# Attention on TensorE: the side work at other places among the fills, and one 256-column mask product for two tiles of a bank

### What is the reference?

```python
h = _layernorm(x, axis=-1) * (1 + ca) + sa
x = x + ga * _L1_attn_ref(h, L1_attn_w_qkv, L1_attn_w_out, L1_attn_head_scales, L1_attn_head_dirs)
...
scores = jnp.einsum('bhqd,bhkd->bhqk', q, k) * SCALE
causal = jnp.tril(jnp.ones((Tx, Tx), dtype=bool))
scores = jnp.where(causal[None, None], scores, -jnp.inf)
q_proj = jnp.einsum('bhtd,hd->bht', q[..., :8], head_dirs)
k_proj = jnp.einsum('bhtd,hd->bht', k[..., :8], head_dirs)
geo_bias = q_proj[..., :, None] * k_proj[..., None, :]
scores = scores + head_scales[None, :, None, None] * geo_bias
attn = jax.nn.softmax(scores, axis=-1)
out = jnp.einsum('bhqk,bhkd->bhqd', attn, v)
out = jnp.transpose(out, (0, 2, 1, 3)).reshape(Bx, Tx, Cx)
return out @ w_out
```

### Which lines change?

The body of `pe_batch`, `dve_batch` and `act_batch` that placed the side work is replaced by `pe_side`, `dve_side` and `act_side`, called after each fill (h, f) in the place of after each head; many items move by one to three fills, the second value product moves from head 11 to head 6, and the banks of some items are swapped. The mask tiles become two copies wide. Fills of two tiles get one mask product of 256 columns, in `pe_scores` through a strided view of the bank (columns 0 to 127 and 384 to 511), in `pe_max` over 256 adjacent columns.

```diff
-        ident_b, mask_q, mask_k = (sb(n, [P, P], BF16) for n in ("ident_b", "mask_q", "mask_k"))
+        ident_b = sb("ident_b", [P, P], BF16)
+        mask_q, mask_k = (sb(n, [P, 2, P], BF16) for n in ("mask_q", "mask_k"))
...
-        PV_BANK = (SIDE_A, SIDE_A, SIDE_A, SIDE_B)
-        TOP_BANK = (SIDE_A, SIDE_B, SIDE_A, SIDE_A)
-        O_BANK = SIDE_B
+        PV_BANK = (SIDE_A, SIDE_A, SIDE_B, SIDE_B)
+        TOP_BANK = (SIDE_B, SIDE_B, SIDE_A, SIDE_A)
+        O_BANK = (SIDE_B, SIDE_B, SIDE_A, SIDE_B)
...
 # pe_max
                 pe.matmul(out, q_stack[0:STACK, h, qt * P:(qt + 1) * P], k_stack[0:STACK, h, 0:w],
-                          start=True, stop=True)
-                last = pe.matmul(bank(MAX_BANK[f])[:, col + w - P:col + w], ident_b[:, :], mask_q[:, :],
-                                 start=False, stop=True, skip_group_check=True)
+                          start=(col == 0), stop=True, skip_group_check=(col > 0))
+            n = len(MAX_TILES[f])
+            lo = MAX_TILES[f][0][0] * P
+            last = pe.matmul(bank(MAX_BANK[f])[:, lo:lo + n * P], ident_b[:, :], mask_q[:, 0:n, :].rearrange("p a n -> p (a n)"),
+                             start=False, stop=True, skip_group_check=True)
...
 # pe_scores
-                          q_stack[0:STACK + N_SHIFT, h, kt * P:T], start=True, stop=True)
-                last = pe.matmul(bank(bk)[:, col:col + P], ident_b[:, :], mask_k[:, :],
-                                 start=False, stop=True, skip_group_check=True)
+                          q_stack[0:STACK + N_SHIFT, h, kt * P:T], start=(col == 0), stop=True, skip_group_check=(col > 0))
+            n = 2 if f == 1 else 1
+            diagonal = bank(f).rearrange("p (a n) -> p a n", n=P)[:, 0:TT:TT - 1, :] if n == 2 else bank(f)[:, 0:P]
+            last = pe.matmul(diagonal, ident_b[:, :], mask_k[:, :, :] if n == 2 else mask_k[:, 0, :],
+                             start=False, stop=True, skip_group_check=True)
...
 # pe_batch: the side work at the ends of heads goes, and instead, after every fill:
+                    pe_side(pe, i, h, f, first, last, turn)
+
+        def pe_side(pe, i, h, f, first, last, turn):
+            at = (h, f)
+            if f == 1 and h % GROUP == 1 and not (last and h + GROUP > HEADS):
+                g = h // GROUP
+                if g:
+                    pe.wait_ge(*oe(i, g))
+                else:
+                    pe.wait_ge(*(neg(i, N_SHIFT) if first else oe(i - 1, NG)))
+                pe_turn_max(pe, *((i, g + 1) if g + 1 < NG else (i + 1, 0)))
+            if at == (0, 2) and not last:
+                pe.wait_ge(*hTl(i + 1, DK))
+                pe_qk(pe, 0)
+            if at == (2, 0) and not last:
+                pe.wait_ge(*neg(i, 2 * N_SHIFT))
+                pe_qk(pe, 1)
+            if at in ((2, 2), (3, 2)) and not last:
+                pe.wait_ge(*qr(i + 1, h - 1))
+                pe_qk(pe, h)
+            if at == (5, 2) and not first:
+                pe.wait_ge(*(neg(i, 2 * N_SHIFT) if last else qr(i + 1, 4)))
+                pe_turn_o(pe, i - 1, 3)
+            if at == (6, 0) and not last:
+                pe.wait_ge(*neg(i, 3 * N_SHIFT))
+                pe_values(pe, i + 1, (0,))
+            if at == (6, 2) and not last:
+                pe.wait_ge(*(qr(i + 1, 4) if first else on(i - 1, NG)))
+                pe_values(pe, i + 1, (1,))
+            if at == (7, 0) and not first:
+                pe.wait_ge(*on(i - 1, NG))
+                pe.wait_ge(*(neg(i, 3 * N_SHIFT) if last else ve(i + 1, 1)))
+                pe_turn_tok(pe, i - 1, 0)
+            if at == (7, 2) and not first:
+                if not last:
+                    pe.wait_ge(*ve(i + 1, 2))
+                pe_turn_tok(pe, i - 1, 1)
+            if at == (9, 0):
+                pe.wait_ge(*(ve(i + 1, 2) if first else yl(i - 1, 2)))
+                pe_turn_o(pe, i, 0)
+            if at == (10, 1) and not first:
+                pe.wait_ge(*on(i, 1))
+                pe_out(pe, i - 1, 0)
+            if at == (10, 2) and not first:
+                pe.wait_ge(*neg(i, 4 * N_SHIFT))
+                pe_out(pe, i - 1, 1)
+            if at == (11, 1):
+                pe.wait_ge(*(on(i, 1) if first else dl(i - 1, 1)))
+                pe_turn_o(pe, i, 1)
+            if at == (11, 2) and not first:
+                pe_turn_delta(pe, i - 1, 0)
+            if at == (12, 2) and turn:
+                pe.wait_ge(*(neg(i, 4 * N_SHIFT) if first else xs(i - 1, 1)))
+                pe_turn_ln(pe, i + 2, 1, SIDE_A)
+            if at == (13, 2) and turn:
+                pe.wait_ge(*hTf(i + 2, 1))
+                pe_turn_ln(pe, i + 2, 0, SIDE_A)
+            if at == (14, 0) and not first:
+                pe.wait_ge(*(oe(i, 3) if last else neg(i + 1, N_SHIFT)))
+                pe_turn_delta(pe, i - 1, 1)
+            if at == (14, 2):
+                pe.wait_ge(*(hTf(i + 2, DK) if turn else xs(i - 1, 1)))
+                pe_turn_o(pe, i, 2)
...
 # pe_pv_bank_free: the waits before the value products of groups 0 (head 4, last batch) and 2 (head 12)
-                pe.wait_ge(*(neg(i, N_SHIFT) if last else qr(i + 1, 3)))
+                pe.wait_ge(*(on(i - 1, 3) if last else qr(i + 1, 3)))
...
-                pe.wait_ge(*(neg(i, 4 * N_SHIFT) if first else xs(i - 1, 1)))
+                pe.wait_ge(*on(i, 2))
...
+        def dve_side(dve, i, at, first, last, norm):
+            RESTS, STATS = ((1, 2), (2, 2), (3, 1), (4, 1)), ((5, 0), (5, 2), (6, 1), (6, 2))
+            NORMS, LOWS = ((8, 2), (9, 0), (10, 0), (10, 1)), ((13, 2), (14, 2))
...
+            if at == (6, 0) and not first:
+                dve_normal(dve, i - 1, 3)
...
+            if at in ((7, 2), (8, 1)) and not first:
+                dve_o_lo(dve, i - 1, (at[0] - 7,))
...
+            if at == (9, 2):
+                dve_normal(dve, i, 0)
+            if at == (11, 2):
+                dve_normal(dve, i, 1)
+            if at == (12, 0) and not first:
+                dve_add(dve, i - 1, 0)
...
+            if at == (14, 1) and not first:
+                dve_add(dve, i - 1, 1)
+            if at == (15, 0):
+                dve_normal(dve, i, 2)
...
+        def act_side(act, i, at, first, last, turn):
+            PART1, PART2 = ((1, 0), (2, 1), (3, 0), (4, 0)), ((2, 0), (3, 1), (4, 1), (5, 0))
...
+            if at in ((6, 1), (7, 0)) and not last:
+                act_values(act, i + 1, (at[0] - 6,))
+            if at in ((7, 1), (8, 0)) and not first:
+                act_o_hi(act, i - 1, (at[0] - 7,))
+            if at in ((10, 2), (11, 0)) and not first:
+                act_delta(act, i - 1, at[0] - 10)
+            if at in ((13, 0), (14, 0)) and turn:
+                act_hT(act, i + 2, at[0] - 13, SIDE_A)
+            if at in ((13, 1), (14, 1)) and turn:
+                act_hT_hi(act, i + 2, at[0] - 13)
```

More of the change, by code:

```diff
@@ L1189, in pe_turn_o @@
             for n in range(TT):
-                last = pe.transpose(bank(O_BANK)[:, n * P:(n + 1) * P], oT[g % 2][:, n * P:(n + 1) * P], ident[:, :])
+                last = pe.transpose(bank(O_BANK[g])[:, n * P:(n + 1) * P], oT[g % 2][:, n * P:(n + 1) * P], ident[:, :])
             last.then_inc(otp.sem, 1)
         def pe_turn_tok(pe, b, f):
-            pe.wait_ge(*on(b, NG))
             for n in range(TT):
@@ L1228, in pe_batch @@
                 g = h // GROUP
-                after = (i, g + 1) if g + 1 < NG else (i + 1, 0)
                 for f in range(3):
@@ L1238, in pe_batch @@
                         pe_max(pe, i + 1, h + AHEAD - HEADS, f)
[L1239 to L1292, removed]
@@ L1293, in pe_batch @@
-                if h == 14 and turn:
-                    pe.wait_ge(*hTf(i + 2, 1))
-                    pe_turn_ln(pe, i + 2, 0, SIDE_A)
+                    pe_side(pe, i, h, f, first, last, turn)
[60 more added lines that the diff above has]
+                pe_turn_o(pe, i, 2)
@@ L1342, in _ @@
             pe_tail(pe, 7)
-            pe.wait_ge(w_const, 3)
+            pe.wait_ge(w_const, 5)
             pe_tail(pe, HALF_X)
@@ L1361, in _ @@
             b = NB - 1
-            pe.wait_ge(*on(b, 3))
+            pe.wait_ge(*xs(b - 1, 2))
             pe_pv(pe, b, NG - 1)
             pe_turn_o(pe, b, NG - 1)
+            pe.wait_ge(*on(b, NG))
             for f in range(DK):
@@ L1423, in dve_normal @@
         def dve_normal(dve, b, g):
-            src = bank(O_BANK).rearrange("p (q h c) -> p q h c", q=TT, h=GROUP)
+            src = bank(O_BANK[g]).rearrange("p (q h c) -> p q h c", q=TT, h=GROUP)
             dve.wait_ge(*otp(b, g + 1))
@@ L1477, in dve_batch @@
                         dve_neg_max(dve, *((i, g + 1) if g + 1 < NG else (i + 1, 0)))
[L1478 to L1503, removed]
+                    dve_side(dve, i, (h, f), first, last, norm)
+        def dve_side(dve, i, at, first, last, norm):
+            RESTS, STATS = ((1, 2), (2, 2), (3, 1), (4, 1)), ((5, 0), (5, 2), (6, 1), (6, 2))
```

(42 more changed lines are left out.)

### What does the profiler show before the change?

One profiled execution on the slowest core, in us unless ns is written; L12 is line 12 of the kernel. 1 busy time (PEld: TensorE's weight loads), 2 busy tenths in 40 slices (PEclk: granted clock), 3 DMA queues, 4 the chain that ended last, 5 costly groups with the idle time before them and its releaser, 6 DMA issues. The chain is left out here.

```text
span 2594.7 us, 45213 instructions
## 1 busy us (share of the span) xinstructions
PE 2247.9 (87%) x15010; PEld 1665.2 (64%) x15010; DVE 1617.8 (62%) x3570; ACT 1315.2 (51%) x2260; POOL 436.6 (17%) x364
## 2 busy tenths in 40 slices
PE   7999999999699998488888888888888883279997
PEld 6766666676588886355555655655666573169896
DVE  4667666766444444776666666666666575755654
ACT  3656565565355554645555555555555552034442
POOL 0000000000011112501111111111110031046663
PEclk8999999999799998799999999999999986589998
DMA  3300000000100000132233233333232148046543
GB/s 111 120 0 0 0 0 0 0 0 0 33 0 0 0 0 19 47 87 77 74 82 77 73 81 78 81 85 85 77 75 75 25 161 272 0 144 131 121 92 33
DMA packets 122975, 156.64 MB, mean 60 GB/s; under 512 B 26896, under 2 KB 104096, under 8 KB 122784
## 3 DMA queue, kind: packets, MB, share of 16 engines
q1 hardware_dynamic: 104480, 129.85, 17.9%
q0 software_dynamic: 14336, 25.44, 5.2%
q10 hardware_dynamic: 4096, 0.53, 0.1%
HBM read 96.26 MB, written 58.98 MB: 60 GB/s over the span
## 5 line engine op out<-in xcount | busy, mean ns | idle before, releaser
L1401 DVE TENSOR_REDUCE at_top<-psum 128x1 f32<-128x512 f32 (+3 forms) x1024 | 458.8, 483 | 287.5 <-PE psum L1125 287.3
L1584 ACT ACTIVATE out_x<-psum 128x512 f32<-128x512 f32 (+1 forms) x768 | 386.4, 531 | 356.8 <-PE psum L1143 354.2
L1141 PE MATMUL psum<-out_x 98*128 98x512 bf16 (+3 forms) x1024 | 281.6, 302 | 24.8 <-DMA out_x<-at_neg_top 15.3
L1123 PE MATMUL psum<-out_x 96*128 96x512 bf16 (+3 forms) x1024 | 280.2, 301 | 9.9 <-DMA out_x<-qk_parts 9.3
L1125 PE MATMUL psum<-at_mask_q,at_ident_b 128*128 128x128 bf16 x1024 | 198.6, 220 | 0.0
L1143 PE MATMUL psum<-at_mask_k,at_ident_b 128*128 128x128 bf16 x1024 | 198.5, 220 | 0.0
L1141 PEld LDWEIGHTS psum<-out_x 98*128 98x128 bf16 x1024 | 99.9, 98 | 115.9 <-ACT out_x L1584 35.7
L1155 PE MATMUL psum<-out_x,at_values 128*32 128x512 f32 (+3 forms) x2048 | 151.8, 437 | 11.9 <-ACT out_x L1584 11.0
L1123 PEld LDWEIGHTS psum<-out_x 96*128 96x128 bf16 x1024 | 100.6, 98 | 63.3 <-issue 9.7
L2385 POOL DMA_INDIRECT out<-ex_result,slot_tokens x64 | 119.0, 1859 | 103.1 <-DVE ex_result L2517 88.5
L1155 PEld LDWEIGHTS psum<-out_x,at_values 128*32 128x32 f32 x2048 | 61.0, 110 | 93.8 <-issue 64.5
(11 more groups left out here) (403 smaller groups left out, 5869.3 us busy)
## 6 DMA issues: line engine op xcount, KB each, us to landing
out_x<-qk_parts SPq DMA_DIRECT2D x128, 192.0 KB
out_x<-qk_parts SPq DMA_DIRECT2D x128, 128.0 KB
qk_parts<-at_q_parts SPq DMA_DIRECT2D x96, 128.0 KB
qk_parts<-at_k_parts SPq DMA_DIRECT2D x96, 128.0 KB
x_residual<-in_x SPq DMA_DIRECT2D x16, 512.0 KB, 3.8
out_x<-qk_parts SPq DMA_DIRECT2D x128, 64.0 KB
token_rows<-ro_h_tok SPq DMA_DIRECT2D x16, 512.0 KB, 3.0
token_rows<-ro_gate_row SPq DMA_DIRECT2D x16, 512.0 KB, 4.1
```

What stands on the lines that cost most here:

```text
L1123: pe.matmul(out, q_stack[0:STACK, h, qt * P:(qt + 1) * P], k_stack[0:STACK, h, 0:w], start=True, stop=True)
L1141: pe.matmul(bank(bk)[:, col:col + w], k_stack[0:STACK + N_SHIFT, h, kt * P:(kt + 1) * P], q_stack[0:STACK + N_SHIFT, h, kt * P:T], start=T ...
L1401: dve.tensor_reduce(top[:, h, qt:qt + 1], bank(MAX_BANK[f])[:, col:col + w], AX.X, ALU.max).then_inc(mxr.sem, 1)
L1584: act.activation(probs[:, slot(h), 512 * f:512 * f + w], bank(f)[:, 0:w], ACT.Exp).then_inc(ex.sem, 1)
```

### How fast was the old version?

| | |
|---|---|
| time, median of 3 runs (lowest to highest) | 2603.57 us (2599.26 to 2610.87) |
| the profiled execution: its time, its span | 2596.58 us, 2594.7 us |
| mean granted TensorE clock of the span | 0.947 |
| TensorE busy, share of the span | 2247.9 us, 87% |
| VectorE busy, share | 1617.8 us, 62% |
| ScalarE busy, share | 1315.2 us, 51% |
| row maxima on VectorE (L1401) | x1024, 458.8 us, mean 483 ns |
| exponentials on ScalarE (L1584) | x768, 386.4 us, mean 531 ns |
| the two groups of mask products on TensorE (L1125, L1143) | x1024 each, 198.6 and 198.5 us |

### What did the forecast say?

TensorE was taken to bound the steady attention, its idle time being what can be lost. From 2604 us, 72 for less idle time and 2 for the mask product came off and 16 were given back: 2546 us, range 2505 to 2588.

### Did it help?

New time over old: 0.9696, so faster.

| | before | after |
|---|---|---|
| time, median (lowest to highest) | 2602.27 us (2599.26 to 2610.87) | 2524.81 us (2523.23 to 2525.71) |
| ratio, 95% interval | | 0.9696 (0.9673 to 0.9720) |
| span of the profiled execution | 2594.7 us | 2523.9 us |
| mean granted TensorE clock | 0.947 | 0.944 |
| TensorE busy, share of the span | 2247.9 us, 87% | 2237.5 us, 89% |

The kernel became 77 us faster by the medians. The two profiled executions lie 70.8 us apart, since that of before was 5.7 us faster than its median and that of after 0.9 us slower than its own. Executions of the kernel before spread more than those after, and the longer ones show a lower granted clock (2607.07 us at 0.941, 2594.36 us at 0.946). In the traces the gain lies in the attention: the 14 batches between the second and the last start of a first projection took 847.5 us before and 778.5 after, 69.0 less.

What follows compares the result with a forecast made beforehand.

Steps and rivals of the forecast that it cites:

- the main mechanism: Attention: one more fill or other work between a step and its reader shortens TensorE's waits in front of side work.
- What sets the pace: Steady attention: TensorE sets the pace; its idle time, 7.3 us per batch of some 60, is what can be lost.
- The factor of 15 batches: Attention: the 4.8 us less idle per batch counted for 15 batches that have all the side work, 72 us.
- smaller waits: Attention, TensorE: the remaining short waits, not named singly, counted into the 4.8 us less idle per batch.
- half of the layer-norm wait: Second layer-norm transpose, 11.5 us in ten batches: the pair stays one head apart and keeps perhaps half its wait.
- one counterterm: Head 13 to head 0: shorter stretch with the same VectorE reductions and the row transfer gives back 1 us per batch, 16 us.
- The wait for the value copy: Token transposes, 10.2 us in ten batches: a whole value product and two fills at heads 6 and 7 should end it.
- The mask product: Wider mask product on TensorE: removes almost nothing, as two narrow cost about one wide; estimated gain 2 us in all.
- The term that was too small: Attention: 4.8 us less TensorE idle time per batch, times 15 batches, 72 us.
- The way to the slower side: Heads 13 to 15: fills wait for reductions and row transfer, idle 9 us per batch, 2630 us; slower by over 0.5%: 0.07.

### Why was the prediction right, and which term was too small?

The prediction gave 2546 us (2505 to 2588); measured were 2524.81 us against 2602.27. The direction and the main mechanism held, and the gain was 77 us where 58 were forecast. Some 7 of the 19 us between them stand in no trace: the profiled executions of before and after are only 70.8 us apart, as that of before was 5.7 us faster than its median.

**What sets the pace.** It was said that TensorE sets the pace in the steady attention and that its idle time, 7.3 us in a batch of 60.7, is what can be lost. Right. The granted clock was 1.00 from 1400 to 1900 us in both kernels (0.947 and 0.944 over the span), the busy time of VectorE and ScalarE stayed, and the batch fell to 55.60 us, 5.10 us less, as its idle time fell from 7.35 to 3.12. The factor of 15 batches was a little high: 14 batches gave 69.0 us, and the stretch ahead of them grew by 1.1.

**The main cause: TensorE stands still less in front of side work.** In the kernel before, side work often stood one fill behind the step that fed it, so that TensorE waited for another engine's answer in its own order. The change puts one or more fills more between, and gives some products another bank. With the placement alone and the narrow mask products put back, the kernel took 2526.35 us, 1.5 us more than the changed one and less than the 2.4 us by which three medians of the kernel before differ. With two readers of the negated maxima put back to their old places on TensorE, one fill earlier, and nothing else touched, TensorE's wait for the maxima in 600 us rose from 4.9 to 20.3 us and the time by 26 us, to 2551.05.

**How far this is shown.** Three runs that each undid one piece (the readers of the maxima 26 us, the token transposes close behind the value product 4.1, the bank at head 12 9.3) account for 40 of the 77 us. The rest is read from the timeline. The orders of VectorE and ScalarE changed as well, and no run puts them back, so their share of the remaining gain is open.

**The stalls one by one.** Of one batch, in us:

| in front of | forecast | before | after |
|---|---|---|---|
| second projection, waits for the maxima | about 0.4 left | 0.90 | 0.34 |
| first value product, waits for the maxima | nearly gone | 1.19 | 0.16 |
| token transposes, wait for the value copy | gone | 1.04 | 0 |
| first fill of head 8: row transfer or exponential | not placed | 1.0 | 0.81 |
| output product | not named | 0.28 | 0.64 |
| value product, head 12 | not named | 0.77 | 0 |
| transposes of o and of the layer norm, head 13 | not named | 0.25 and 0.60 | 0 |
| second layer-norm transpose; transposes of o after | half left | 1.15 | 0.68 |
| fill at head 0, waits for a reduction | 1 us new, with the row transfer | 0 | 0.50 |

What went is 4.9 us per batch against 4.8 forecast; what came new or grew is 0.86 against 1.0. Net 4.05 us, where 3.7 were forecast. That 4.9 met 4.8 so closely is in part luck. The places that the prediction named gave 3.1 us, and its "smaller waits" 1.8, of which 0.77 came from a bank that it did not name. Its half of the layer-norm wait came out by another way: the second layer-norm transpose waits no more, and the 0.68 us stand in front of the transposes of o, which now share the bank SIDE_A with the layer norm and wait for the copy out of it. The place of one counterterm was wrong. It was said that the row transfer would bind between head 13 and head 0; in both kernels it binds at head 8, and the stall there did not grow.

**The wait for the value copy did not go only by the work in between.** The prediction said that a value product and two fills between the copy and its reader would end it. In the kernel before, three fills and four transposes already stood between the value product and its reader, and TensorE still waited 1.04 us. The timeline of ScalarE before, and two lines of the one after, show why:

```profile
1624.63 0.60 ACT L1584 ACTIVATE out_x<-psum 128x512 f32<-128x512 f32 x1 [2.80 <-PE psum L1143]
1624.71 1.48 ACTq L1589 DMA_DIRECT2D out_x<-at_neg_top  x2
1626.36 0.60 ACT L1605 ACTIVATE at_v_tok<-psum 128x512 f32<-128x512 f32 x1 [1.13 <-issue]
```
```profile
1585.64 1.16 ACTq L1603 DMA_DIRECT2D out_x<-at_neg_top  x2
...
1588.22 0.59 ACT L1619 ACTIVATE at_v_tok<-psum 128x512 f32<-128x512 f32 x1
```

ScalarE has to issue the two row transfers (until 1626.19) before it copies, and it issues them behind the exponential of a fill that stood behind the value product. So the copy started 2.8 us after the last value product had. After the change that fill stands ahead of the value product, the transfers are issued while it runs, and the copy starts 1.2 us after it. With the token transposes only one fill behind the value product in the changed kernel, TensorE waited 0.84 us, less than the 1.04 with three fills and four transposes before. The earlier issue of the transfers thus has a part in this gain; how large a part no run tells. The layer-norm copy stands behind such issues too, in both kernels.

**The mask product** was forecast at 2 us, and the runs agree: a wide one takes 0.113 us to the next start and a narrow one 0.058, so two narrow ones cost 3 to 4 ns more than one wide, and 32 such pairs per batch make 0.1 us. Alone in the kernel before it gave 2.3 us (ratio 0.9990, 0.9978 to 1.0001), which is not beyond the noise. The Trainium skill, "TensorE: Matmul & The Clock Gate", section "Wait — 56ns, not 53.3ns?", states a fixed cost of about 2.5 ns per product beside its columns at the full clock, 55.6 ns for 128 columns. By that figure merging two saves an estimated 2.5 ns; the trace agrees in kind, with 58 ns and 3 to 4 ns.

**The term that was too small** is the step that took the displayed idle time for the whole cost of the stalls ("4.8 us less idle per batch, times 15 batches ...: 72 us"). A batch became 5.10 us shorter; the stalls of the table account for 4.05 and the masks for 0.14. The rest, 0.9 us, sits in what that view doesn't count. One more stall, in front of the second fill of head 0 before, is shown with 0.14 us of idle time, too short to be listed. And a product is shown for 0.22 us although the next may start 0.06 us after it, so each stall is shown 0.16 us too short, as the timeline of before shows:

```profile
1606.37 0.27 PE L1123 MATMUL psum<-out_x 96*128 96x256 bf16 x1
1606.48 0.22 PE L1125 MATMUL psum<-at_mask_q,at_ident_b 128*128 128x128 bf16 x1
1607.60 0.50 PE L59 MATMUL psum<-at_hT_hi,at_wk_hi 128*128 128x512 f32 x1 [0.90 <-DVE at_neg_top L1420]
```

From start to start it is 1.12 us where 0.06 would do: 1.06 us lost, 0.90 shown. Ten stalls became six, and four fewer are 0.64 us per batch, nearly 10 us in all. With the 0.14 shown of the tenth these make 4.97 of the 5.10 us; 0.1 us per batch is left. The Trainium skill, "Perfetto Trace Analysis", section "Tensor Engine Instruction (MATMUL, LD_WEIGHTS)", says that the reported end of a product is an estimate and not a measurement; the starts in this trace fit that, since they are 0.06 us apart under durations of 0.22.

**Stalls that hide one another.** With the first token transposes moved to one fill behind the value product, TensorE waited 0.84 us per batch for the copy, yet the kernel took 2528.89 us, only 4.1 us more: the wait for the row transfer behind it was gone in exchange. I had expected the same of the stall at head 5, and it did not come: with the readers of the maxima put back, the wait for the row transfer shrank by 0.27 us, and another stall of 0.40 us arose, so that in sum nothing was hidden.

**A bank that looked like an exponential.** The 0.77 us in front of the value product at head 12 stood in the waits under ScalarE's exponential. It was the bank: a residual addition on VectorE that ended at the same 1648.08. With that wait alone put back into the changed kernel it took 2534.15 us, 9.3 us more, and the stall was 0.9 us.

**The way to the slower side** was a new wait in heads 13 to 15 for VectorE's reductions and the row transfer, larger than what went. A wait for the reductions came, 0.5 us per batch and a tenth of the gain, but just behind, at head 0; none for the row transfer came there.

### What carries over to other kernels?

Where one engine sets the pace and works in the order written, list its stalls over one period by the timeline, and for each ask what other work of its own could stand between the step that feeds it and the reader; one or two short pieces were enough here, where waits of 0.9 and 1.2 us fell to 0.34 and 0.16. Look also at what the engine that feeds the reader has to do first in its own order, transfers that it issues among it. Count a stall from start to start, not by the idle time shown, and do not add up stalls that follow one another and whose releasers run on meanwhile. Where a wait is put down to an instruction that the program doesn't wait for, look for another one that ended in the same moment, above all a reader of the bank that is about to be written.

### What did the runs show of the hardware?

The negated maxima go out in two transfers of 4 KB each. In the changed kernel they land in 2.2 us (median; shortest 1.7, longest 7.3), but at heads 6 to 8, where stores and loads of 64 to 192 KB are under way, in 4.4 to 7.3 us, and TensorE waits for them. DMA issues after, 1641 to 1649 us (copies, KB each, median us to landing):

```profile
...
out_x<-qk_parts SPq DMA_DIRECT2D x2, 192.0 KB
qk_parts<-at_q_parts SPq DMA_DIRECT2D x3, 128.0 KB
...
out_x<-qk_parts SPq DMA_DIRECT2D x2, 64.0 KB
out_x<-at_neg_top ACTq DMA_DIRECT2D x2, 4.0 KB, 5.6
```

That the large transfers are the reason was not tried. 512 products and weight loads less, of 15010, made only some 2 us: at these sizes the weight loads (0.10 us each) ran beside the products, and the time to the next start goes by the columns (0.058 us for 128, 0.113 for 256).
